# Order of copies, loads and filler matmuls in the layer-norm prologue of a linear-attention and gate kernel

**Trace summary.** How to read it: one execution, slowest core, us unless ns; L and a number is a source line. 1 busy time by engine, 2 the same in 40 slices (tenths; PEclk the granted TensorE clock), 3 DMA queues, 4 the chain that set the end, 5 groups by cost and what they waited for, 6 DMA issues and landing times.

```text
span 799.0 us, 12243 instructions; the slowest of 8 cores (784.1 to 799.0 us)
## 1 busy us (share of the span) xinstructions
PE 750.2 (94%) x3795; PEld 352.1 (44%) x3795; DVE 499.9 (63%) x745; ACT 262.6 (33%) x336; POOL 43.4 (5%) x90
## 2 busy tenths in 40 slices
PE   0699999999999999989999999999999899899996
PEld 0354444455544444434444444444444344344442
DVE  4540002898468757668667697787952435778877
ACT  3562221455411211112121212445356666311111
POOL 0021100000200000000100000000001001112100
PEclk9999999999999999999999999999999999999999
DMA  8999994650783388844495820121467874989972
GB/s 238 245 169 167 186 193 140 154 172 18 123 144 104 52 160 191 151 162 120 122 194 150 210 80 16 44 65 39 166 215 189 260 245 155 212 161 254 236 243 106
DMA packets 40669, 124.86 MB, mean 156 GB/s; under 512 B 5632, under 2 KB 6784, under 8 KB 36640
## 3 DMA queue, kind: packets, MB, share of 16 engines
q1 hardware_dynamic: 29088, 90.53, 37.3%
q0 software_dynamic: 11520, 33.56, 27.3%
HBM read 142.81 MB, written 14.81 MB: 197 GB/s over the span
## 4 chain that ended last, share of the span: by engine, by line
PE 79%; DMA 8%; DVE 7%; issue 4%; ACT 1%; SPq 1%; DVEq 0%; ACTq 0%
PE pm L1318 59%; PE pm L1267 14%; PE kvp L1297 2%; PE pt L1254 2%; DMA od<-QR 2%; DVE XT L832 1%; DMA m_RB<-rc 1%; DMA xf<-x 1%; DMA rc<-m_dc 1%; DMA WS<-ws 1%; DVE m_E L829 1%; PE pt L1290 1%; PE pt L1279 1%; DMA WM<-ws 1%; DVE m_bst L770 1%
## 5 line engine op out<-in xcount | busy, mean ns | idle before, releaser
L1318 PE MATMUL pm<-WT,SX 128*128 128x512 bf16 x512 | 120.9, 379 | 0.8 <-DVE m_E L894 0.7
L1318 PE MATMUL pm<-WR,SX 128*128 128x512 bf16 x512 | 121.4, 380 | 0.0
L1318 PE MATMUL pm<-WR,XT 128*128 128x512 bf16 x512 | 121.0, 379 | 0.0
L1267 PE MATMUL pm<-XT,WQ 128*128 128x512 bf16 x512 | 113.0, 383 | 2.5 <-DVE XT L784 2.5
L829 DVE TENSOR_TENSOR m_E<-pm,m_E 128x512 f32<-128x512 f32 x79 | 54.4, 689 | 60.6 <-PE pm L1318 60.6
L559 ACT ACTIVATE m_KSj<-m_Kt,m_decf 128x512 bf16<-128x512 f32 x32 | 23.1, 722 | 196.6 <-DVE m_Kt L829 196.6
L1267 PEld LDWEIGHTS pm<-XT,WQ 128*128 128x128 bf16 x512 | 50.2, 99 | 63.4 <-issue 5.1
L1318 PEld LDWEIGHTS pm<-WR,SX 128*128 128x128 bf16 x512 | 50.1, 98 | 60.1 <-issue 1.1
L1318 PEld LDWEIGHTS pm<-WR,XT 128*128 128x128 bf16 x512 | 49.6, 98 | 59.6 <-issue 1.3
L1318 PEld LDWEIGHTS pm<-WT,SX 128*128 128x128 bf16 x512 | 48.4, 98 | 54.8 <-issue 3.0
L770 DVE BATCH_NORM_STATS2 m_bst<-xf 128x6 f32<-128x512 f32 x64 | 39.5, 680 | 49.2 <-DMA xf<-x 49.2
(11 more groups left out here) (139 smaller groups left out, 864.5 us busy)
## 6 DMA issues: line engine op xcount, KB each, us to landing
xf<-x SPq DMA_DIRECT2D x16, 1024.0 KB, 10.0
WM<-ws SPq DMA_DIRECT2D x32, 512.0 KB, 6.0
WS<-ws SPq DMA_DIRECT2D x15, 1024.0 KB, 7.4
WQ<-wq POOLq DMA_DIRECT2D x16, 512.0 KB, 18.7
WR<-wk POOLq DMA_DIRECT2D x16, 512.0 KB, 11.5
WR<-wv POOLq DMA_DIRECT2D x16, 512.0 KB, 13.7
m_RB<-rc SPq DMA_DIRECT2D x32, 256.0 KB, 6.9
xres<-xT SPq DMA_DIRECT2D x16, 512.0 KB, 9.3
```

What stands on the lines that cost most here:

```text
L1267: m = E.matmul(out=pm[u % 4][:, :], lhsT=WQ[dq][:, kc * 128:(kc + 1) * 128], rhs=XT[:, kc * SEQ + tt * 512:kc * SEQ + (tt + 1) * 512], sta ...
L1318: m = E.matmul(out=bank, lhsT=lhs(k), rhs=rhs(k), start=(first and k == 0), stop=(last and k == 7), skip_group_check=True)
```

**Old kernel.**

| what | value |
|---|---|
| median of 3 runs | 797.81 us (796.15 to 799.39) |
| profiled execution | 800.52 us, span of its slowest core 799.0 us |
| spans of the eight cores | 784.1 to 799.0 us |
| PE busy | 750.2 us, 94% of the span |
| DVE busy / ACT busy | 499.9 us, 63% / 262.6 us, 33% |
| PE waits for ACT or DVE on the first eight tiles | 14.8 + 9.4 + 2.5 us |
| DMA engines busy, first 80 us | 0.9 or more of nearly every slice |

**Computes.**

```python
xn = layernorm(x) * ln_weight + ln_bias            # x: (4, 2048, 2048), eps 1e-5
Q = relu(xn @ Wq.T + bq); K = relu(xn @ Wk.T + bk); V = xn @ Wv.T + bv   # 16 heads of 128
decay = exp(-arange(2048) / 2048)
Q = Q * decay; K = K * decay
KV = einsum('bhnd,bhne->bhde', K, V); Ksum = K.sum(axis=tokens)
Z = 1 / (Q . Ksum + 1e-6)
s = (Q @ KV * Z).merge_heads() @ Wo.T + bo
g = silu((xn @ sign(weight).T) * max(abs(weight)) * gamma + beta)
return x + s * g
```

**Patch.** ScalarE copies a tile's PSUM bank before it takes the next tile's deviation and normalisation, and VectorE's order is changed with it. The fourth tile (tile 3) is normalised in two halves, the low 1024 columns on ScalarE and the high ones on VectorE. TensorE runs matmuls on a zeroed buffer into an unused PSUM bank ahead of the first four transposes. Tiles 4 to 7 are transposed after units 2, 3, 4 and 5; units 0 and 6 wait for VectorE's copies only before their ninth matmul. The load of x tiles 4 to 6 waits for one more normalisation, that of tile 7 and later for the VectorE half as well; WQ1 is issued behind x1 and not behind x2. The WQ and Wo loads share their semaphores, with higher counts for Wo (those hunks are left out below).

```diff
--- before.py
+++ after.py
...
@@ -292,7 +292,9 @@
         def sync_prog(E):
             def load_x(i):
                 if i >= NXF:
-                    E.wait_ge(sem["xnd"], i - NXF + 1)
+                    E.wait_ge(sem["xnd"], max(i - NXF + 1, min(i - NXF + 2, 4)))
+                if i >= 7:
+                    E.wait_ge(sem["xnv"], 1)
                 E.dma_start(out=xf[i % NXF][:, :], in_=ap["x"][i * 128:(i + 1) * 128, :]
                             ).then_inc(sem[f"x{i % NXF}_in"], 16)
 
@@ -474,13 +476,15 @@
             for v in (Vxi, Vxj):
                 E.memset(v[:, :].rearrange("p (h c) -> p h c", c=129)[:, :, 128:129], 1.0).then_inc(sem["cst"], 1)
             E.memset(Ks4[:, :], 0.0).then_inc(sem["cst"], 1)
+            E.memset(QR[0][:, 0:512], 0.0).then_inc(sem["cst"], 1)
             for dq in range(KC):
 
                 if dq < 7:
-                    E.wait_ge(sem[f"x{(dq + 1) % NXF}_in"], 16 * ((dq + 1) // NXF + 1))
+                    last = (1, 1, 3, 4, 5, 6, 7)[dq]
+                    E.wait_ge(sem[f"x{last % NXF}_in"], 16 * (last // NXF + 1))
                 if dq == 14:
                     E.wait_ge(sem["xnd"], 8)
-                E.dma_start(out=WQ[dq][:, :], in_=ap["wq"][dq * 128:(dq + 1) * 128, :]).then_inc(sem[f"wq{dq}_in"], 16)
+                E.dma_start(out=WQ[dq][:, :], in_=ap["wq"][dq * 128:(dq + 1) * 128, :]).then_inc(sem[f"wqo{dq}_in"], 16)
             E.wait_ge(sem["exp"], 2)
             E.tensor_scalar(out=epsd[:, :], in0=epsd[:, :], scalar1=EPS_ATT, scalar2=0.0,
                             op0=ALU.mult, op1=ALU.add).then_inc(sem["epsd"], 1)
...
@@ -542,6 +546,12 @@
                 E.activation(out=xn[i % 2][:, :], in_=xf[i % NXF][:, :], func=AF.Identity,
                              scale=rstd[:, i:i + 1], bias=nmr[:, i:i + 1]).then_inc(sem["xnd"], 1)
 
+            def normalise_low(i):
+                E.wait_ge(sem["nm"], i + 1)
+                E.wait_ge(sem["tr1"], i - 1)
+                E.activation(out=xn[i % 2][:, 0:1024], in_=xf[i % NXF][:, 0:1024], func=AF.Identity,
+                             scale=rstd[:, i:i + 1], bias=nmr[:, i:i + 1]).then_inc(sem["xnd"], 1)
+
             def trans_out(i):
                 E.wait_ge(sem["tr0"], i + 1)
                 E.copy(out=XTv[:, 0:8, i * 128:(i + 1) * 128],
@@ -625,30 +635,35 @@
             E.sqrt(out=warm[:, :], in_=epsc[:, :])
             deviation(0)
             normalise(0)
-            for i in range(1, 4):
-                deviation(i)
-                normalise(i)
-                trans_out(i - 1)
+            trans_out(0)
+            deviation(1)
+            normalise(1)
+            trans_out(1)
+            deviation(2)
+            normalise(2)
+            deviation(3)
+            trans_out(2)
+            normalise_low(3)
             trans_out(3)
+            E.wait_ge(sem["c_in"], 16)
+            q_out(0)
             deviation(4)
             normalise(4)
-            E.wait_ge(sem["c_in"], 16)
-            q_out(0)
+            q_out(1)
+            q_out(2)
+            trans_out(4)
             deviation(5)
             normalise(5)
-            q_out(1)
-            trans_out(4)
+            q_out(3)
+            trans_out(5)
             deviation(6)
             normalise(6)
-            q_out(2)
-            trans_out(5)
-            q_out(3)
+            q_out(4)
+            trans_out(6)
             deviation(7)
             normalise(7)
-            q_out(4)
-            trans_out(6)
+            trans_out(7)
             q_out(5)
-            trans_out(7)
             E.activation(out=decf[:, :], in_=cst[:, C_POS:C_POS + TT], func=AF.Exp,
                          scale=-1.0 / SEQ).then_inc(sem["exp"], 1)
             E.wait_ge(sem["pos_in"], 64)
@@ -783,6 +798,14 @@
                 E.wait_ge(sem["tr1"], i + 1)
                 E.tensor_copy(out=XTv[:, 8:16, i * 128:(i + 1) * 128],
                               in_=ptb[1].rearrange("p (kc t) -> p kc t", t=128)).then_inc(sem["tev"], 1)
+
+            def normalise_high(i):
+
+                E.wait_ge(sem["nm"], i + 1)
+                E.wait_ge(sem["tr1"], i - 1)
+                E.tensor_scalar(out=xn[i % 2][:, 1024:2048], in0=xf[i % NXF][:, 1024:2048],
+                                scalar1=rstd[:, i:i + 1], scalar2=nmr[:, i:i + 1], op0=ALU.mult,
+                                op1=ALU.add).then_inc(sem["xnv"], 1)
 
             def pair(a):
 
...
@@ -1045,19 +1068,23 @@
             scales(0)
             E.wait_ge(sem["c_in"], 16)
             E.tensor_copy(out=idb[:, :], in_=idf).then_inc(sem["idb"], 1)
-            for i in range(1, 4):
+            stats(1)
+            scales(1)
+            trans_out(0)
+            stats(2)
+            scales(2)
+            stats(3)
+            trans_out(1)
+            scales(3)
+            normalise_high(3)
+            trans_out(2)
+            trans_out(3)
+            stats(4)
+            scales(4)
+            for i in range(5, 8):
                 stats(i)
+                trans_out(i - 1)
                 scales(i)
-                trans_out(i - 1)
-            trans_out(3)
-            for i in range(4, 7):
-                stats(i)
-                scales(i)
-            trans_out(4)
-            stats(7)
-            trans_out(5)
-            scales(7)
-            trans_out(6)
             trans_out(7)
 
             E.wait_ge(sem["rs"], 8)
@@ -1250,6 +1277,8 @@
                 for half in range(2):
                     if i:
                         E.wait_ge(sem["tev" if half else "tea"], i)
+                    if half and i == 3:
+                        E.wait_ge(sem["xnv"], 1)
                     for k in range(7):
                         E.transpose(out=ptb[half][:, k * 128:(k + 1) * 128],
                                     in_=xn[i % 2][:, (8 * half + k) * 128:(8 * half + k + 1) * 128],
@@ -1260,10 +1289,15 @@
 
             def q(u):
                 dq, tt = q_unit(u)
-                E.wait_ge(sem[f"wq{dq}_in"], 16)
+                E.wait_ge(sem[f"wqo{dq}_in"], 16)
                 if u >= 4:
                     E.wait_ge(sem["q_ev"], u - 3)
+                tiles = {0: 4, 6: 8}.get(u)
+                if tiles:
+                    E.wait_ge(sem["tea"], tiles)
                 for kc in range(KC):
+                    if tiles and kc == 8:
+                        E.wait_ge(sem["tev"], tiles)
                     m = E.matmul(out=pm[u % 4][:, :], lhsT=WQ[dq][:, kc * 128:(kc + 1) * 128],
                                  rhs=XT[:, kc * SEQ + tt * 512:kc * SEQ + (tt + 1) * 512],
                                  start=(kc == 0), stop=(kc == KC - 1))
@@ -1331,17 +1365,25 @@
                 E.wait_ge(sem["c22"], n + 1)
                 product(pm[n % 2][:, :], lambda k: xa_lhs(2 * b + 1, 1, k), cols(WT4), False, True, "p4")
 
+            def warm(n):
+
+                for _ in range(n):
+                    E.matmul(out=kvp[:, 0:512], lhsT=QR[0][:, 0:128], rhs=QR[0][:, 0:512], start=True, stop=True)
+
+            E.wait_ge(sem["cst"], 6)
+            E.wait_ge(sem["x0_in"], 16)
+            warm(13)
             E.wait_ge(sem["idb"], 1)
-            for i in range(4):
+            transposes(0)
+            for i in range(1, 4):
+                warm(6)
+                E.wait_ge(sem["ag"], i + 1)
+                warm(6)
                 transposes(i)
-            E.wait_ge(sem["tea"], 4)
-            E.wait_ge(sem["tev"], 4)
             for u in range(6):
                 q(u)
-                if u in (1, 2, 4, 5):
-                    transposes({1: 4, 2: 5, 4: 6, 5: 7}[u])
-            E.wait_ge(sem["tea"], 8)
-            E.wait_ge(sem["tev"], 8)
+                if u >= 2:
+                    transposes(u + 2)
             for u in range(6, NU):
                 q(u)
             for n in range(NKV):
...
```

More of the change, by code:

```diff
@@ L36 @@
     + [f"wr{s}{j}_in" for s in range(2) for j in range(4)]
-    + [f"x{i}_in" for i in range(NXF)] + [f"wq{i}_in" for i in range(KC)]
+    + [f"x{i}_in" for i in range(NXF)] + [f"wqo{i}_in" for i in range(KC)]
     + [f"qs{i}_out" for i in range(4)] + ["od_out", "qr_in"]
-    + [f"ws{i}_in" for i in range(2)] + [f"wo{i}_in" for i in range(KC)]
+    + [f"ws{i}_in" for i in range(2)]
     + [f"xr{i}_in" for i in range(4)] + [f"y{i}_out" for i in range(3)]
-    + ["cst", "idb", "exp", "epsd", "bn", "ag", "ln_sq", "rs", "nm", "xnd", "tr0", "tr1", "tea", "tev",
+    + ["cst", "idb", "exp", "epsd", "bn", "ag", "ln_sq", "rs", "nm", "xnd", "xnv", "tr0", "tr1", "tea", "tev",
        "q_mm", "q_ev",
@@ L526, in pool_prog @@
                     E.dma_start(out=wo_half(do, half), in_=ap["wo"][do * 128:(do + 1) * 128, half * 1024:half * 1024 + 1024]
-                                ).then_inc(sem[f"wo{do}_in"], 16)
+                                ).then_inc(sem[f"wqo{do}_in"], 16)
         def act_prog(E):
@@ L977, in os_first @@
             def os_first(n):
-                E.wait_ge(sem[f"wo{2 * n + 1}_in"], 32)
```

(3 more changed lines are left out.)

**Estimate beforehand.** The prediction took unit 6's start, bound partly by TensorE and by weight loads, to set the end. Fillers (up to 1.8 us), halving (about 1) and copies summed to about 3 us, 794.8; weight waits left 1.5 us: 796.3 us, between 792.5 and 799.0.

**Outcome.** Change in run time: -0.44%.

The changed kernel took 794.09 us (median of 8 runs, 793.46 to 795.32), the kernel before 797.89 us beside it; the ratio is 0.9956, interval 0.9938 to 0.9975. The forecast was 796.3 us.

A forecast was written before the change was run, and what follows sets the result against it.

The forecast's parts named there:

- what that clock is worth: First two query units: 8.72 us against 6.90 us for later ones; a TensorE kept busy by fillers saves up to 1.8 us.
- the start of unit 6 is what counts: Unit 6, first to need all eight token tiles: TensorE almost never idles afterwards, so moving its start moves the end about equally.
- I expect the weight loads to take most of that back: Query units 2, 3 and 5: TensorE waits for weights take back most of about 3 us; 1.5 us gain taken.
- the slack: Before unit 5: WQ5 lands at 54.0 us, the unit began at 54.39 us, leaving only 0.4 us.
- its main case: WQ5 lands where it did; units 0 to 2 gain, TensorE waits, unit 6 moves about 0.4 us plus a few tenths.
- a side case worth half of the gain: Loads ahead of unit 6: delayed x loads leave more room for weights, so perhaps half of the 3 us stays.
- the gain of the split tile and of the earlier copies: Fourth tile's 2.09 us normalisation halved saves about 1 us; copies free PSUM about 2 us earlier per tile, counted little more.
- the prediction's sum of 3 us: Start up to unit 6: fillers, halved normalisation and earlier copies together save about 3 us, giving 794.8 us if nothing else binds.
- the way to slower: WQ1 competes with x2, x3; later x loads land x7, WQ5 some 3 us later: about 801 us; slower by over 0.5%: 0.07.

**Why the prediction was right, and which step of it was not.**

The forecast was 796.3 us, 1.5 us less than before, between 792.5 and 799.0 us, with a change of over 0.5% at 0.20. Measured were 794.09 us against 797.89 us, a ratio of 0.9956 (0.9938 to 0.9975). The sign and the range hold, and the change stays just within 0.5%; the gain was sized at less than half. Below, the mean span is the span of a core, averaged over the eight cores and over the runs; it fell by 2.6 us, from 790.5 to 787.9 us.

**Main cause: TensorE's clock at the start.** The filler matmuls are what made the kernel faster. Without them the otherwise unchanged new kernel took 797.05 us, a ratio of 0.9993 (0.9975 to 1.0012) to the old one; put alone into the old kernel they gave 0.9975 (0.9954 to 0.9997) and took 1.9 of the 2.6 us off the mean span. The trace shows how: with fillers the first three query units took 10.52 us and seven transposes 0.55 us, without them 12.60 and 0.91 us. Thirteen fillers ran at 0.42 us each, the pace of 1.2 GHz, after 8.7 us without work, and the twelve that followed at 0.23 us, that of 2.4 GHz. The Trainium skill, page "TensorE: Matmul & The Clock Gate", section "What's actually happening", has the lower level as the default that activity lifts; the trace agrees, with 0.42 us falling to 0.23 us.

**Right, but not in full: what that clock is worth.** The prediction took 1.8 us from two units at 8.72 us against 6.90 us. The three units with and without fillers differ by 2.1 us. It left out the transposes ahead of them: a tile's set took 1.06 us with fillers and 1.87 us without, and the fillers alone started unit 0 2.0 us earlier (30.0 against 32.0 us over the cores).

**Right in kind: the start of unit 6 is what counts.** The prediction said that what moves the first unit that needs all eight tiles moves the end by about as much. Delayed by 24 matmuls, that unit came 4.0 us later and the mean span grew by 5.0 us. In the change itself unit 6 moved by 1.4 us, near the 1.5 us of the forecast, and the mean span by 2.6 us.

**Wrong in size: "I expect the weight loads to take most of that back".** The mechanism is there. Unit 3 waited 1.44 us for its slice on the slowest core, and where units 3 to 5 used slices that had landed long before, unit 6 started 1.8 us earlier (1.2 us without core 6, where WQ5 landed 3 us or more after that of the others) and the mean span fell by another 1.0 us. In that run unit 6 stood 3.2 us and the mean span 3.7 us ahead of the old kernel. The loads thus took 1.0 us of 3.7 by the mean span, and 1.8 of 3.2 at unit 6 in one profile of each kernel.

The step that failed is the slack. The prediction had unit 6 move by 0.4 us and a few tenths if WQ5 landed where it did, as unit 5 began 0.4 us after that landing on the slowest core (a start read from the chain of waits; the timeline has 54.23 us, 0.3 us after it). WQ5 did land there (52.7 us before, 52.9 after, over the cores), and unit 6 moved by 1.4 us: over the eight cores unit 5 had begun at 54.1 us, 1.4 us after WQ5. It begins at 53.2 us now, 0.3 us after it.

It also said that only WQ1 is issued earlier, and counted on no earlier slice in its main case. WQ2, WQ3 and WQ4 landed 4.4, 2.5 and 1.1 us earlier, though WQ3 was issued 3.2 us later on the slowest core: the fifth x tile was held back and landed 3.1 us later, and the slices had the room. The load order does this by itself: with the old one and all else changed they landed at 37.4, 43.9 and 47.7 us, against 33.4, 41.8 and 47.0 us. The prediction had this as a side case worth half of the gain, and took that half; it was the case that came. The Trainium skill, page "DMA: Bandwidth & Descriptors", section "Queues, rings and completion order", says that each engine takes turns between the queues that have work. The trace agrees so far as it goes: later x, earlier slices, and x tile 7 only 1.0 us later.

**Wrong: the gain of the split tile and of the earlier copies.** The prediction counted 1 us for the halved normalisation. The halves do overlap (1.24 and 0.81 us in place of 2.09 us), but with the old load order and the old order of tiles 4 to 7 the new order for the first four tiles gave a mean span of 788.7 us, and the fillers alone gave 788.6 us. Unit 0 came 0.7 us earlier (29.3 against 30.0 us), and unit 6 did not; with the new load order no run takes these parts away alone. The fillers themselves cover most of the 1 us: the transposes of the fourth tile start 1.16 us after ScalarE's half is done on every core, behind twelve fillers, and 0.25 us after it in the kernel without fillers. That the prediction's sum of 3 us comes near the 3.2 us of unit 6 without waits for slices is thus in part luck: the transposes, which it left out, stand against a halving of which 0.7 us showed at unit 0.

**Not foreseen: the parts depend on each other.** With fillers, but the old load order, the kernel took 796.92 us, a ratio of 0.9988 (0.9972 to 1.0005), and the mean span was 790.2 us, against 788.6 us with the fillers alone. Three units in a row reach WQ3 before it lands; TensorE idled 2.6 us on one core, and then worked at about half the granted clock. With the transposes back after units 1, 2, 4 and 5, and ScalarE and VectorE in their old order from tile 4 on, the same kernel took 795.75 us. So the moved transposes need the new load order. Whether the new load order would gain anything with the transposes in their old places, no run shows.

**Not realised: the way to slower.** The x loads came later, as the prediction feared (tile 7 by 1.0 us), but WQ5 did not follow them.

What stays open: unit 6 moved by 1.4 us, the mean span by 2.6 us and the slowest core by 3.8 us. Some 0.6 us of the 3.8 is scatter of the old kernel, which took 797.2 and 797.4 us beside the experiments and 797.89 us here. PE's waits after unit 6 add up to 10.7 us before and 8.8 us after in the two profiles, averaged over the cores. Falls of the granted clock after unit 6 do not explain the rest: the profile before has five over the eight cores, the one after seven. One profile of each kernel can't tell whether the change causes it or the run.

**What to carry to other kernels.**

Look at the pace of the first matmuls after a load-bound start: where they run at half the pace of later ones, matmuls on an unused bank while the engine would wait bring the clock up. They are free only while the wait lasts: here the last twelve held the fourth tile back by about 0.9 us (1.16 against 0.25 us). Before moving work ahead, list when each load lands that it will need: an order that meets a load too early can lose twice, by the wait and by the clock after it. Read the slack ahead of such a load on every core: it was 0.3 to 0.4 us on the slowest core and 1.4 us on the mean of the eight. Test such parts each alone and each left out, since here neither the loads and orders without fillers nor the fillers with new order and old loads gained anything that shows.

**What the hardware showed that was not expected.**

A wait can be followed by slower work. On core 6 of the changed kernel TensorE waited 2.38 us for WQ4, and the unit after it took 5.30 us in place of 3.61:

```profile
46.28 0.22 PE L1286 MATMUL pt<-m_idb,xn 128*128 128x128 bf16 x1
...
48.88 5.30 PE L1301 MATMUL pm<-XT,WQ 128*128 128x512 bf16 x16 [2.38 <-DMA WQ<-wq]
...
56.91 3.61 PE L1301 MATMUL pm<-XT,WQ 128*128 128x512 bf16 x16 [1.83 <-DMA WQ<-wq]
```

```profile
48.00:53.50 5.50, 4.62 (x14) 1.82 (x15) 2.89 (x6) 2.09 (x1) 4.23 (x8) 0.69 0.99 142
53.50:62.00 8.50, 6.08 (x52) 3.55 (x49) 1.50 (x4) 4.82 (x6) 1.07 (x2) 1.00 1.03 156
```

The granted clock was 0.69 over that stretch and 1.00 in the next: unit 4 took 1.7 us longer. Here that cost nothing, as unit 5 then still waited 1.83 us for WQ5, which landed at 56.7 us on this core and at 50.7 to 53.5 us on the others; that load is why unit 6 started at 62.2 us against 57.0 to 59.1 us. Where no wait for a slice follows, the loss stays: with the old load order and all else changed, two cores had such a fall behind a late WQ3, and unit 6 started on them at 61.8 and 62.0 us, against 58.4 to 60.5 us on the other six. In the kernel before, core 3, the slowest, had the same much later, after a late load:

```profile
350.85 1.22 DVE L825 TENSOR_REDUCE m_maxg<-WM 128x1 f32<-128x1024 f32 x1 [5.31 <-DMA WM<-ws]
...
355.02 0.40 PE L1297 MATMUL kvp<-m_Vxi,m_KSi 128*128 128x129 bf16 x4 [2.99 <-DVE m_Vxi L829]
```

```profile
356.90:360.30 3.40, 3.40 (x10) 1.16 (x9) 2.77 (x5) 0.09 (x1) 0.00 (x0) 0.50 0.00 0
```

VectorE waited 5.31 us for a load, TensorE 2.99 us for VectorE, and 10 matmuls then took 3.40 us at a granted clock of 0.50, the 1.2 GHz level. The fall is not certain: on every core of that profile TensorE waited 2.4 us for VectorE, to an end between 681 and 694 us, and the clock fell behind it on cores 0, 1 and 3 but not on the other five.

In nearly every run, one core of each neighbouring pair (0 and 1, 2 and 3, and so on) is slower. Over the runs of the kernel before, the slower of a pair has a mean span of 793.8 us and the faster one 787.1 us; after the change 791.1 and 784.6 us. The two of such a pair differ by less than 3 us in 0.5% of the cases in the kernel before, cores 0 and 2, 1 and 3, 4 and 6, 5 and 7 in 43% of them.
